# Mixing between the two layers of a fused cross-attention and expert kernel: from three ranges to four groups of two tiles

### What is the reference?

```python
x = x + tanh(g_xattn[0]) * L0_xattn(layernorm(x), ctx, ...)
x = x + tanh(g_ffn[0])   * L0_ffn(layernorm(x), ...)        # 60 experts, top 4, plus shared
# the mixing starts here: z is one row per batch
z = mean(proj(scan(ctx)), axis=1)                           # the summary, computed early
y = layernorm(x) + z
y = (y - mean(y)) / sqrt(var(y) + 1e-5) * gamma + beta
x = x + tanh(g_xattn[1]) * y
# the next line's layernorm is the last pass of the mixing
x = x + tanh(g_ffn[1])   * L1_ffn(layernorm(x), ...)        # 8 experts, top 2, plus shared
```

### Which lines change?

The mixing works on four groups of two tiles. All four late tiles of the shared expert are added before it. GpSimd does the first half of the sum of the four expert rows (`halve`), the roots as a power of -0.5 (`root`), and `x + tg * beta` (`based`); gamma and beta are scaled by the gate once. VectorE skips the first normalisation's mean, which the second normalisation removes: one operation makes `x * rstd + summary`. Group g+1's sum and first statistics stand between the steps of group g. ScalarE keeps only the last application of each group.

```diff
@@ tiles and late tiles @@
-MIX = ((0, QT), (QT, HT), (HT, NT))
...
-        self.late = {0: (4, 5), 2: (6,), 3: (7,)} if shared > 512 else {0: (4, 5, 6, 7)}
+        self.late = {0: (4, 5, 6, 7)}
@@ -413,9 +410,9 @@
                     sp.wait_ge(x3_ready, 1)
                     store_rows(y, NT - QT, NT)
                 else:
-                    for q, (lo, hi) in enumerate(MIX):
+                    for q in range(B):
                         sp.wait_ge(f["x_ready"], q + 1)
-                        store_rows(y, lo, hi)
+                        store_rows(y, q * QT, (q + 1) * QT)
@@ -664,9 +661,40 @@
                     next_x(b + 2)
             update(B - 2)
             power(var_o, B)
-            for y in LAYERS:
-                dispatch(y)
-                experts(y)
+            def halve(g):
+                v = yk[:, g * QT:(g + 1) * QT, :]
+                gp.wait_ge(got[g], 16)
+                gp.tensor_tensor(v[:, :, 0:2 * D], v[:, :, 0:2 * D], v[:, :, 2 * D:4 * D], ALU.add).then_inc(halved, 1)
+            def root(g, n):
+                t = slice(g * QT, (g + 1) * QT)
+                gp.wait_ge(var_mixed, n)
+                gp.tensor_tensor(rstd[:, t], vare[:, t], mhalf[:, t], ALU.pow).then_inc(root_mixed, 1)
+            def mixing():
+                for n in ("gamma", "beta"):
+                    step.add(gp.tensor_scalar(R[n], R[n], tg[:, 1:2], None, ALU.mult))
+                step.wait()
+                halve(0)
+                halve(1)
+                for g in range(B):
+                    t = slice(g * QT, (g + 1) * QT)
+                    root(g, 3 * g + 1)
+                    gp.tensor_tensor(xn[:, t, :], x_sb[:, t, :], bc(R["beta"], 1, QT), ALU.add).then_inc(based, 1)
+                    root(g, 3 * g + 2)
+                    if g + 2 < B:
+                        halve(g + 2)
+                    root(g, 3 * g + 3)
+            dispatch(L0)
+            experts(L0)
+            mixing()
+            dispatch(L1)
+            experts(L1)

         @block.vector
         def _(dve):
@@ -1112,63 +1140,67 @@
                         step.done(V.tensor_tensor(yk[:, i, 0:n * D], yk[:, i, 0:n * D], yk[:, i, n * D:2 * n * D], ALU.add))
                     V.tensor_tensor(x_sb[:, i, :], x_sb[:, i, :], yk[:, i, 0:D], ALU.add).then_inc(f["combined"], 1)

-            roots = [0]
-            def deviation(src, n):
-                for i in range(n):
-                    step.add(V.bn_stats(st[:, i, :], src(i)))
+            def sum_up(g):
+                v, xq = yk[:, g * QT:(g + 1) * QT, :], x_sb[:, g * QT:(g + 1) * QT, :]
+                dve.wait_ge(halved, g + 1)
+                step.done(V.tensor_tensor(v[:, :, 0:D], v[:, :, 0:D], v[:, :, D:2 * D], ALU.add))
+                step.done(V.tensor_tensor(xq, xq, v[:, :, 0:D], ALU.add))
+            def spread(g, src):
+                tiles = range(g * QT, (g + 1) * QT)
+                for t in tiles:
+                    step.add(V.bn_stats(st[:, t, :], src[:, t, :]))
                 step.wait()
-                for i in range(n):
-                    step.add(V.bn_aggr(mv[:, i, :], st[:, i, :]))
+                for t in tiles:
+                    step.add(V.bn_aggr(mv[:, t, :], st[:, t, :]))
                 step.wait()
...
+                V.tensor_scalar(vare[:, g * QT:(g + 1) * QT], mv[:, g * QT:(g + 1) * QT, 1], LN_EPS, None, ALU.add).then_inc(var_mixed, 1)
+            def mix():
+                dve.wait_ge(fs[0]["shared_added"], 1)
+                sum_up(0)
+                spread(0, x_sb)
+                for g in range(B):
+                    tiles = range(g * QT, (g + 1) * QT)
+                    if g + 1 < B:
+                        sum_up(g + 1)
+                    dve.wait_ge(root_mixed, 3 * g + 1)
+                    for t in tiles:
+                        step.add(V.scalar_tensor_tensor(out=tmp[:, t, :], in0=x_sb[:, t, :], scalar=rstd[:, t:t + 1], in1=summary[:, g, :],
+                                                        op0=ALU.mult, op1=ALU.add))
+                    step.wait()
+                    spread(g, tmp)
+                    dve.wait_ge(based, g + 1)
+                    for t in tiles:
+                        step.add(V.scalar_tensor_tensor(out=tmp[:, t, :], in0=tmp[:, t, :], scalar=mv[:, t, 0:1], in1=R["gamma"],
+                                                        op0=ALU.subtract, op1=ALU.mult))
+                    step.wait()
+                    dve.wait_ge(root_mixed, 3 * g + 2)
+                    for t in tiles:
+                        step.add(V.scalar_tensor_tensor(out=x_sb[:, t, :], in0=tmp[:, t, :], scalar=rstd[:, t:t + 1], in1=xn[:, t, :],
+                                                        op0=ALU.mult, op1=ALU.add))
+                    step.wait()
+                    spread(g, x_sb)
+                    if g + 1 < B:
+                        spread(g + 1, x_sb)
+                    dve.wait_ge(root_mixed, 3 * g + 3)
+                    V.scalar_tensor_tensor(out=shift[:, g * QT:(g + 1) * QT], in0=mv[:, g * QT:(g + 1) * QT, 0], scalar=-1.0,
+                                           in1=rstd[:, g * QT:(g + 1) * QT], op0=ALU.mult, op1=ALU.mult).then_inc(shift_ready, 1)
+            route(L0)
+            shared(L0)
+            experts(L0)
+            shared_out(L0, range(HT, NT))
+            dve.wait_ge(fs[0]["sh_free"], NT)
+            mix()
+            route(L1)
+            shared(L1)
+            experts(L1)
+            combine(L1, 0, NT)


         @block.scalar
@@ -1342,20 +1374,13 @@
                                 act.wait_ge(f["o_y"], v + 1)
                                 A.activation(e_y[:, 0, :], bank[6][:, 0:D], ACT.Copy, scale=table_x[:].bitcast(F32)[:, 2:3]).then_inc(f["o_yev"], 1)

-            roots = [0]
-            def root(n):
-                roots[0] += 1
-                act.wait_ge(var_act, roots[0])
-                A.activation(sdev[:, 0:n], vare[:, 0:n], ACT.Sqrt).then_inc(sdev_ready, 1)
-            def apply(lo, hi, count, dst, signal):
-                act.wait_ge(shift_ready, count)
-                for i, t in enumerate(range(lo, hi)):
-                    step.add(A.activation(dst[:, t, :], x_sb[:, t, :], ACT.Identity, bias=shift[:, i:i + 1], scale=rstd[:, i:i + 1]))
+            def apply(g):
+                act.wait_ge(shift_ready, g + 1)
+                for t in range(g * QT, (g + 1) * QT):
+                    step.add(A.activation(xn[:, t, :], x_sb[:, t, :], ACT.Identity, bias=shift[:, t:t + 1], scale=rstd[:, t:t + 1]))
                 step.wait()
-                act.sem_inc(signal, 1)
+                act.sem_inc(fs[1]["x_ready"], 1)

             def take_x(q):

@@ -1363,22 +1388,15 @@
                     act.wait_ge(xT_full, q * CC + c + 1)
                     A.copy(xnT[:, c, q * HT * P:(q + 1) * HT * P], bank[4 + c][:]).then_inc(xT_ev, 1)

...
             for y in LAYERS:
                 if y.n:
-                    for q, (lo, hi) in enumerate(MIX):
-                        mix(q, lo, hi)
+                    for g in range(B):
+                        if g == B - 1:
+                            step.done(A.activation(krow[:], krow[:], ACT.Exp))
+                        apply(g)
+                        if g % 2:
+                            take_x(g // 2)
                 act.wait_ge(fs[y.n]["ld_gate"], 16)
                 route(y)
                 shared(y)
@@ -1776,7 +1794,7 @@
-                pe.wait_ge(fs[1]["x_ready"], q + 2)
+                pe.wait_ge(fs[1]["x_ready"], 2 * q + 2)
```

More of the change, by code:

```diff
@@ L236, in build @@
         yk = part([NT, KM * D])
-        sdev = sb("sdev", [P, HT])
-        newton = sb("newton", [P, HT])
-        shift = sb("shift", [P, HT])
+        shift = sb("shift", [P, NT])
         ld_x0, ld_x, ld_small, ld_wqo, ld_wkv = map(sem, ("ld_x0", "ld_x", "ld_small", "ld_wqo", "ld_wkv"))
@@ L258, in build @@
         job_full, job_act, job_dve = sem("job_full"), sem("job_act"), sem("job_dve")
-        var_act, sdev_ready, shift_ready, applied = sem("var_act"), sem("sdev_ready"), sem("shift_ready"), sem("applied")
+        var_mixed, root_mixed, shift_ready, halved, based = map(sem, ("var_mixed", "root_mixed", "shift_ready", "halved", "based"))
         seq_pe, seq_dve, x3_ready = sem("seq_pe"), sem("seq_dve"), sem("x3_ready")
@@ L549, in experts @@
                 step.done(gp.memset(xg[:], 0.0))
-                gp.wait_ge(f["rows_st"], 16 * (len(MIX) if y.n else B))
+                gp.wait_ge(f["rows_st"], 16 * B)
                 gp.wait_ge(f["tab_ld"], 16)
@@ L1121, in deviation @@
+            def spread(g, src):
+                tiles = range(g * QT, (g + 1) * QT)
+                for t in tiles:
+                    step.add(V.bn_stats(st[:, t, :], src[:, t, :]))
                 step.wait()
-                for i in range(n):
-                    step.add(V.bn_aggr(mv[:, i, :], st[:, i, :]))
+                for t in tiles:
```

(9 more changed lines are left out.)

### What did one profiled run look like?

One profiled execution on the slowest core, in us unless ns is written; L12 is line 12 of the kernel. 1 busy time (PEld: TensorE's weight loads), 2 busy tenths in 40 slices (PEclk: granted clock), 3 DMA queues, 4 the chain that ended last, 5 costly groups with the idle time before them and its releaser, 6 DMA issues.

```text
span 642.5 us, 10719 instructions
## 1 busy us (share of the span) xinstructions
PE 519.7 (81%) x3402; PEld 352.5 (55%) x3402; DVE 361.0 (56%) x1058; ACT 228.2 (36%) x460; POOL 303.9 (47%) x302
## 2 busy tenths in 40 slices
PE   3899999999997998934999999999840338929992
PEld 1567677666665645402777767777520323516772
DVE  6897879887985587101444444444178746113435
ACT  3376758666772221100232323333211232102330
POOL 2230151263155047777777777777300002768750
PEclk9999999999997798975999999999885558968997
DMA  8300202200000710001788988887260000725935
GB/s 293 119 35 2 68 1 82 94 3 1 3 3 0 224 45 2 2 2 41 232 275 257 237 257 262 268 268 229 90 269 1 0 0 1 246 69 180 307 141 197
DMA packets 40735, 77.14 MB, mean 120 GB/s; under 512 B 8786, under 2 KB 16666, under 8 KB 40560
## 3 DMA queue, kind: packets, MB, share of 16 engines
q1 hardware_dynamic: 31664, 63.82, 30.9%
q0 software_dynamic: 9024, 12.72, 6.5%
HBM read 69.79 MB, written 14.57 MB: 131 GB/s over the span
## 4 chain that ended last, share of the span: by engine, by line
PE 65%; DVE 11%; POOL 8%; DMA 7%; issue 5%; ACT 3%; SPq 0%; POOLq 0%; DVEq 0%; ACTq 0%
PE bank L1693 15%; PE bank L1711 10%; PE bank L1513 9%; POOL table L524 7%; PE bank L1499 6%; PE bank L1528 5%; PE bank L1666 4%; PE bank L1701 3%; PE bank L1683 3%; PE bank L1414 2%; PE bank L1422 2%; DMA stage<-in_w 2%; DVE stage L1112 2%; PE bank L1620 1%; DVE st L1120 1%
## 5 line engine op out<-in xcount | busy, mean ns | idle before, releaser
L1693 PE MATMUL bank<-stage 128*128 128x352 f32 x312 | 111.1, 480 | 1.7 <-DMA stage<-in_w 0.9
L535 POOL DMA_INDIRECT token_y<-stage,table_sb x78 | 79.8, 1024 | 31.8 <-issue 18.0
L529 POOL DMA_INDIRECT stage<-rows_x,table_sb x78 | 79.3, 1017 | 27.9 <-issue 18.9
L770 DVE CUSTOM_DVE_ANT_0 stage<-bank,stage 128x512 f32<-128x512 f32 x128 | 80.7, 687 | 15.2 <-PE bank L1499 12.3
L1225 ACT ACTIVATE stage<-bank 128x512 f32<-128x512 f32 x128 | 69.5, 598 | 47.5 <-PE bank L1513 47.5
L1711 PE MATMUL bank<-stage,e_hT 88*128 88x256 f32 x312 | 81.6, 383 | 1.0 <-DVE e_hT L1055 1.0
L1048 DVE TENSOR_TENSOR e_h<-e_act,bank 128x176 f32<-128x176 f32 x78 | 26.3, 337 | 87.3 <-ACT e_act L1307 87.3
L1513 PEld LDWEIGHTS bank<-ident,stage 128*128 128x128 f32 x512 | 55.2, 141 | 35.2 <-issue 32.8
L1513 PE MATMUL bank<-ident,stage 128*128 128x128 f32 x512 | 69.9, 278 | 3.1 <-ACT stage L1225 2.7
L1307 ACT ACTIVATE e_act<-bank 128x176 f32<-128x176 f32 x78 | 24.7, 317 | 134.1 <-PE bank L1693 134.1
L1711 PEld LDWEIGHTS bank<-stage,e_hT 88*128 88x128 f32 x312 | 59.9, 192 | 22.7 <-DVE e_hT L1055 1.5
(11 more groups left out here) (220 smaller groups left out, 714.0 us busy)
## 6 DMA issues: line engine op xcount, KB each, us to landing
stage<-in_w SPq DMA_DIRECT2D x30, 704.0 KB
stage<-in_w SPq DMA_DIRECT2D x48, 352.0 KB
stage<-token_y SPq DMA_DIRECT2D x4, 1024.0 KB, 8.0
stage<-in_w SPq DMA_DIRECT2D x18, 176.0 KB
stage<-in_ctxT SPq DMA_DIRECT2D x4, 512.0 KB, 4.3
stage<-in_mask SPq DMA_DIRECT2D x4, 512.0 KB, 8.0
stage<-token_y SPq DMA_DIRECT2D x4, 512.0 KB, 5.5
rows_x<-xn SPq DMA_DIRECT2D x6, 256.0 KB, 9.8
```

Of the source, the lines that this page charges most:

```text
L529: gp.indirect_dma_start(out=xg[:, u, :], out_offset=None, in_=xn_dram[y.n][:, :], in_offset=bass.IndirectOffsetOnAxis(column[:, 0:1], 0), ...
L535: gp.indirect_dma_start(out=y_dram[y.n][:, :], out_offset=bass.IndirectOffsetOnAxis(column[:, 1:2], 0), in_=e_y[:, u, :], in_offset=None, ...
L770: V.tensor_tensor_reduce(out=z_sb[:, s % 2, j, :], in0=bank[j][:], in1=mask[:, b % 2, k // 4, :], scale=-1.0, scalar=BIG, op0=ALU.add, op1 ...
L1693: last = M.matmul(bank[2 + u % 2][:, 0:2 * I_EXP], xgT[:, u, c, :], w13[:, u, c, :], start=(c == 0), stop=(c == CC - 1))
```

### What were the times without the change?

| | |
|---|---|
| time, median of 3 runs (lowest, highest) | 646.22 us (641.87, 649.62) |
| profiled execution: its own time, its span | 644.25 us, 642.5 us |
| busy in the span: TensorE matmul, VectorE, ScalarE, GpSimd | 519.7, 361.0, 228.2, 303.9 us |
| 462 to 486 us: TensorE, VectorE, ScalarE, GpSimd busy; granted clock | 10.55, 16.73, 2.79, 0.00 us; 0.78 |
| 486 to 498 us: the same | 0.00, 9.23, 2.12, 0.00 us; 0.50 |
| 498 to 522 us: the same | 5.55, 19.38, 6.01, 0.00 us; 0.50 |

### What was predicted before the run?

VectorE was taken to bound the kernel between the layers. Mixing from about 473.0, four groups (33 us) and 2.5 us of roots end at 508.5; TensorE starts at 509.7 instead of 524.2, 14.5 us less: 631.5 us, range 625.5 to 638.

### Faster or slower?

The edit saved 1.4% of the run time.

| | before | after |
|---|---|---|
| median of the runs (lowest, highest) | 646.38 us (641.87, 649.62), 4 runs | 636.21 us (631.66, 638.44), 4 runs |
| ratio after to before, 95% interval | | 0.9859 (0.9816 to 0.9901) |
| profiled execution: own time, span | 644.25, 642.5 us | 631.66, 629.9 us |
| TensorE's end of the late tiles to its turn of the last half | 51.63 us | 43.02 us |
| VectorE, ScalarE, GpSimd busy in that stretch | 39.59, 12.80, 0.00 us | 37.67, 7.03, 19.98 us |

By the ratio the kernel is 1.4% faster (9.1 us of 646); the medians lie 10.2 us apart. In the profiled executions the mixing, from TensorE's last matmul of the late tiles to the transposes of the last half, is 8.6 us shorter. The profiled execution of after was the fastest of its four, so the span's 12.6 us are more than the change gives at the median.

A forecast was written before the change was run, and what follows sets the result against it.

The forecast's parts named there:

- VectorE's chain in the mixing sets layer 1's start: Between the layers: VectorE steps and ScalarE hand-overs bound the kernel; 14.5 us saved there passes through to layer 1.
- a group costs VectorE 8.2 us, 33 for four: Mixing, VectorE per group: additions 1.44, statistics 3.84, fused pairs 2.76, shift 0.2 us; 33 us for four groups.
- the three pairs of fused operations: Mixing, VectorE: three pairs per group at 0.92 us each with gaps, 2.76 us a group.
- GpSimd has room: Mixing, GpSimd per group: three roots of 0.72 us, base row about 1.2, halving 2.34; 5.7 us against VectorE's 8.2.
- The forecast held 37.2: Forecast mixing stretch, from TensorE's end of the late tiles at about 472.6 to its start at 509.7 us.
- The way to lose that was named: Mixing: GpSimd and VectorE delay each other, 23 us show instead of 2.5, about 652 us; slower by over 1%: 0.02.
- 2.5 us of roots show: Mixing: interleaved statistics hide most GpSimd roots; 2.5 us allowed for those that show, the last group's above all.
- the change first costs time: Mixing's start: VectorE waits for all four late tiles, starting about 473.0 us; before, it began ahead of two.
- ScalarE's last application halves and its table load leaves the chain: Mixing's end: ScalarE's last application covers two tiles, not four, about 1.05 us instead of 2.07; table load off the chain.

### Why was the prediction right in its direction and too high in its gain?

The main cause of the faster time: the mixing between the layers, which layer 1 waits for, went from 51.6 to 43.0 us, counted from TensorE's end of the late tiles to its transposes of the last half. 5.9 of these 8.6 us hang on the order of the groups: with all operations kept and only the interleaving undone, the mixing took 48.9 us, and VectorE waited 7.5 us for roots instead of 2.6. Before the change it had waited 6.8 us there for ScalarE, so moving the roots to GpSimd would not have shortened the waits without the new order. The other 2.7 us are all the rest together, which no run took apart: VectorE's own work is 9.6 us less (39.6 us of busy time before; 37.7 after, of which 7.7 are a new stall), and ScalarE's last application is 1.0 us shorter. For the whole kernel, undoing the interleaving moved the ratio to the kernel before from 0.9859 to 0.9917, with intervals that overlap.

A *halving* below is GpSimd's first half of the sum of the four expert rows, a *base row* its `x + tg * beta`, a *root* its power of -0.5. Point by point:

- That VectorE's chain in the mixing sets layer 1's start, and that a shorter one passes through: right. The medians moved by 10.2 us and the mixing by 8.6 in the profiled executions. The 1.6 us between the two lie within the uncertainty of the ratio (0.9816 to 0.9901, or 6.4 to 11.9 us) and were not settled. In the profiled executions the two stretches behind the mixing were 0.9 and 2.0 us shorter after the change, at granted clocks of 0.78 and 0.89 against 0.75 and 0.87; that the change does this is not shown.
- That a group costs VectorE 8.2 us, 33 for four: right for VectorE alone and wrong beside GpSimd. In the run in which GpSimd's last two halvings and all base rows were cut to two columns of each tile, a group came every 7.9 us; after the change the first two came every 10.8 (475.97 to 486.77 us). This is the term that was mis-sized: the three pairs of fused operations were put at 2.76 us a group, their price of before, taken from a stretch in which GpSimd was idle; in the first group they took 1.76 + 0.88 + 2.88 = 5.52 us.
- That GpSimd has room, 5.7 us of work against 8.2: true as a sum and beside the point. Its long operations hold VectorE: a pair of fused operations took 1.76 us beside a base row and 2.88 beside a halving, against 0.88. Cutting the halvings inside the groups shortened the mixing by 4.0 us, cutting the base rows as well by 3.7 more, to 35.35 us. The forecast held 37.2 (472.6 to 509.7): without the stall it would have been met with 1.8 us to spare. The way to lose that was named, two engines delaying each other, pointed at this pair of engines, but it priced GpSimd's operations as waits in the chain (23 us) and not as VectorE standing still inside its own operations, and the likely case was given none of it.
- That 2.5 us of roots show: right, 2.6 us.
- That the change first costs time, because VectorE waits for all four late tiles: the start itself was right (the first sum 0.55 us behind their end), the cost was not. With the last two tiles' additions moved inside the first group, the kernel took 636.02 us, as with the change: the first sum waited 3.71 us for GpSimd's first halving, which had waited for the gathers, and was then held 2.2 us by the second.
- That ScalarE's last application halves and its table load leaves the chain: right, 1.09 us instead of 2.07, and the load ran at 506.29 us, 6.7 us ahead of the last shift.

The forecast time, 631.5 us, lay 14.7 us under the median then known, 646.2 (its sum gives 14.5); the medians measured lie 10.2 us apart. The mixing missed its 37.2 us by 5.9: 7.7 us of stall, less 1.8 us that VectorE and the rest of the chain came out cheaper. That the kernel's time came closer than the mixing's, by the 1.6 us above, was not forecast.

### What carries over to other kernels?

Before work is moved from VectorE to GpSimd, look at what VectorE runs at the same moment: in these runs its operations with two tensors in SBUF waited out a long GpSimd operation on SBUF, so that a halving of 2.3 us put beside the critical chain cost the chain 2.0 us, while the same work beside statistics or beside operations that read PSUM and one tensor in SBUF cost nothing. Moving such an operation elsewhere can move the stall along: with the halvings moved ahead, the stall went from the fused operations to the sums. Interleaving two groups is what made the round trip to another engine cheap: waits for roots were 7.5 us in series and 2.6 interleaved.

### What did the runs show of the hardware?

VectorE and GpSimd took turns, nearly whole operations at a time. After the change a fused pair that began 0.13 us into a halving of 2.33 us ended 0.68 us behind it; a whole pair run behind it would have ended 0.88 us behind, and the 0.2 us between are not explained. The Trainium skill (SBUF — State Buffer, "Who interferes with whom") states that a VectorE instruction with two SBUF inputs contends with a GpSimd instruction that reads SBUF. The trace agrees, with 2.88 and 1.76 us for a pair against 0.88.

GpSimd waits too: with the halvings moved ahead, an addition of VectorE ran in its 0.68 us while two halvings were under way, which took 5.71 us together instead of 4.83; the next addition took 2.71 us. The Trainium skill (SBUF — State Buffer, "SBUF: two separate sides") calls it an exclusive lock held for the whole instruction and not a shared bandwidth, and this run bears out the turns: one operation at its full speed, the next held for 2.0 us.

Not held, with one exception, were operations with one SBUF tensor. In after's timeline the late tiles' additions, with one input in PSUM, ran beside the first two halvings:

```profile
465.42 4.83 POOL L669 TENSOR_TENSOR stage<-stage 128x1024 f32<-128x1024 f32 x2 [2.89 <-DMA stage<-token_y]
465.44 0.48 DVE L1057 SCALAR_TENSOR_TENSOR x_sb<-bank,sh_gate_x,x_sb 128x256 f32<-128x256 f32 x1 [2.50 <-PE bank L1648]
468.42 0.48 DVE L1057 SCALAR_TENSOR_TENSOR x_sb<-bank,sh_gate_x,x_sb 128x256 f32<-128x256 f32 x1 [2.50 <-PE bank L1648]
```

They took the same 0.48 us as the one at 471.40 us with GpSimd idle, and with the halvings moved ahead a pair of statistics beside a halving took 0.76 us against 0.75. The exception stays open: in that run the variance's addition on two columns took 1.12 us instead of 0.17 beside a halving, though it has one tensor input; it happened once, and no run tells why.
